# A selective scan between two mixing layers: three side jobs of TensorE move from behind the sums to behind the inputs

**Profiler page.** How to read it: one execution, slowest core, us unless ns; L and a number is a source line. 1 busy time by engine, 2 the same in 40 slices (tenths; PEclk the granted TensorE clock), 3 DMA queues, 4 the chain that set the end, 5 groups by cost and what they waited for, 6 DMA issues and landing times. The chain is left out here.

```text
span 3990.4 us, 101678 instructions
## 1 busy us (share of the span) xinstructions
PE 3514.1 (88%) x33256; PEld 2547.1 (64%) x33256; DVE 3359.2 (84%) x5317; ACT 2686.1 (67%) x5414; POOL 2668.7 (67%) x2449
## 2 busy tenths in 40 slices
PE   7358778889999999999999999999999999852768
PEld 6212235477777877877787777878777777640223
DVE  7969334089999999999999999999999999787850
ACT  5644368667777767777776777777777777555434
POOL 0011110089999999999998999999999999301111
PEclk9669789999999999999999999999999999885979
DMA  8226588642123112213212312211321111550735
GB/s 301 95 84 191 163 252 305 203 84 62 41 53 73 41 39 72 51 40 65 62 42 49 73 41 51 62 52 35 78 54 41 41 39 35 202 199 24 210 92 140
DMA packets 362412, 382.93 MB, mean 96 GB/s; under 512 B 80781, under 2 KB 212493, under 8 KB 361613
## 3 DMA queue, kind: packets, MB, share of 16 engines
q1 hardware_dynamic: 238494, 237.80, 21.0%
q10 hardware_dynamic: 123440, 138.96, 12.2%
HBM read 240.91 MB, written 135.79 MB: 94 GB/s over the span
## 5 line engine op out<-in xcount | busy, mean ns | idle before, releaser
L1557 POOL TENSOR_TENSOR scan_ch<-scan_hs,scan_c_bc 128x512 f32<-128x512 f32 x2048 | 2530.1, 1280 | 214.1 <-DMA scan_c_bc<-projected 127.2
L1518 DVE TENSOR_TENSOR_SCAN scan_hs<-scan_decay,scan_h_last,scan_bx 128x512 f32<-128x512 f32 x2048 | 2439.7, 1258 | 37.4 <-PE scan_bx L1600 34.5
L1381 ACT ACTIVATE scan_decay<-scan_neg_dt,scan_a_pos 128x512 f32<-128x512 f32 x2048 | 1405.6, 711 | 0.2 <-DVE scan_hs L1518 0.2
L1600 PE MATMUL scan_bx<-scan_b_diag,scan_u_time 64*128 64x128 f32 x16384 | 1200.0, 286 | 24.2 <-DVE scan_hs L1518 18.0
L1626 PE MATMUL scan_acc<-spare_spare,scan_ch 128*128 128x128 f32 x8192 | 1194.2, 283 | 19.2 <-POOL scan_ch L1557 9.5
L1600 PEld LDWEIGHTS scan_bx<-scan_b_diag,scan_u_time 64*128 64x128 f32 x16384 | 1004.3, 189 | 290.0 <-DVE scan_hs L1518 157.2
L1626 PEld LDWEIGHTS scan_acc<-spare_spare,scan_ch 128*128 128x128 f32 x8192 | 886.6, 141 | 261.9 <-POOL scan_ch L1557 87.5
L469 POOL TENSOR_TENSOR spare_spare<-spare_spare,ffn_const 128x16 f32<-128x16 f32 x4 | 11.6, 2895 | 454.3 <-DVE spare_spare L317 454.3
L1351 ACT ACTIVATE scan_ln1p<-scan_work 128x512 f32<-128x512 f32 x128 | 76.7, 599 | 313.4 <-PE scan_work L1577 313.4
L479 POOL TENSOR_TENSOR ffn_pre_blk<-ffn_const,ffn_ms 128x128 f32<-128x128 f32 x64 | 26.7, 420 | 345.3 <-PE ffn_xp L594 260.6
L610 PE MATMUL ffn_yp<-ffn_wb,ffn_xpT 128*128 128x512 f32 x512 | 246.4, 627 | 0.0
(11 more groups left out here) (212 smaller groups left out, 3581.4 us busy)
## 6 DMA issues: line engine op xcount, KB each, us to landing
carried_rows<-x_dram SPq DMA_DIRECT2D x32, 1024.0 KB, 6.7
x<-spare_spare ACTq DMA_DIRECT2D x128, 256.0 KB, 3.9
carried_rows<-x SPq DMA_DIRECT2D x32, 1024.0 KB, 7.2
normed<-project_xT ACTq DMA_DIRECT2D x8, 4096.0 KB, 19.1
spare_spare<-normed SPq DMA_DIRECT2D x128, 256.0 KB, 2.8
scan_x_blk<-x SPq DMA_DIRECT2D x128, 256.0 KB, 2.7
x<-scan_o_sb ACTq DMA_DIRECT2D x128, 256.0 KB, 2.2
ffn_rows<-x SPq DMA_DIRECT2D x32, 1024.0 KB, 6.4
```

The source lines that it names most:

```text
L1381: A.activation(decay[:, n % RSLOTS, :], neg_dt[:, j % 2, :], ACT.Exp, scale=a_pos[:, j % DT, n:n + 1]).then_inc(s["decay"], 1)
L1518: V.tensor_tensor_scan(hs[:, n % HSLOTS, :], decay[:, n % RSLOTS, :], bx[n // 2 % 2][:, n % 2::2], h_last[:, j % DT, n:n + 1], ALU.mult, A ...
L1557: POOL.tensor_tensor(ch[:, n % GSLOTS, :], hs[:, n % HSLOTS, :], c_bc[:, par, n, :], ALU.mult).then_inc(s["scaled"], 1)
L1600: mm = PE.matmul(bx[p % 2][:, first:first + P], u_time[rows, j % 2, a, :], b_diag[rows, par, p, a, :, :].rearrange("p t e -> p (t e)"), st ...
```

**Starting point.**

| what | value |
|---|---|
| median of 3 executions | 3980.28 us (3978.29 to 3993.36) |
| profiled execution: its own time | 3992.22 us |
| profiled execution: span | 3990.4 us |
| busy share of the span: PE, weight loads, DVE, ACT, POOL | 88%, 64%, 84%, 67%, 67% |
| mean granted TensorE clock over the span | 0.939 |
| scan of VectorE (L1518), 2048 instructions | 2439.7 us busy, 1258 ns each |
| product with C on GpSimd (L1557), 2048 | 2530.1 us busy, 1280 ns each |
| idle time of VectorE before its scans | 37.4 us, of which 34.5 us ended by PE's `make_inputs` (L1600) |

**Reference program.**

```python
x = x + 0.5 * ffn(layernorm(x))          # TOKENS = 2 x 2048, D = 2048
x = x + attn(layernorm(x))               # the scan: where the change acts
x = x + 0.5 * ffn(layernorm(x))

def attn(x):                             # x here is the layernorm's output
    A = -exp(A_log)                      # D_INNER 2048 x D_STATE 16
    xp = x @ x_proj_w.T                  # 64 columns for dt, 16 of B, 16 of C
    dt = softplus(dt_in @ dt_proj_w.T + dt_proj_b)
    dA = exp(dt[..., None] * A)
    dBx = dt[..., None] * B[:, :, None, :] * x[..., None]
    h = dA_t * h + dBx_t                 # step by step over 2048 tokens
    y = sum over the 16 states of h * C_t
    return y + D * x
```

**Change tried.** In TensorE's program of the scan the sum of state n is put last in its turn, and the three side jobs change places. `add_x` ran behind the sum of state 3, in front of the inputs of the couple made at n = 4; it now runs directly behind those inputs, in front of the sum of state 4. `turn_u` ran behind the sum of state 7, in front of the inputs made at n = 8; it now runs directly behind them, in front of the sum of state 8. `make_z` ran behind the sum of state 14; it now runs between the inputs made at n = 14 and that sum. No instruction is added or taken away, and all waits stay with their operations.

```diff
                     p = n // 2 + 2
                     if n % 2 == 0 and (p < COUPLES or left >= 1):
                         make_inputs(i, j + p // COUPLES, p % COUPLES)
-                    add(i, j, n)
-                    if n == 3:
+                    if n == 4:
                         add_x(i, j)
-                    if n == 7 and left >= 1:
+                    if n == 8 and left >= 1:
                         turn_u(i, j + 1)
                     if n == 14 and left >= 2:
                         make_z(i, j + 2)
+                    add(i, j, n)
 
             make_z(0, 0)
```

**Estimate beforehand.** The prediction took VectorE to bound the scan. A gain of 7 us in disturbed stretches less 3 us for later loads put the time 4 us off 3980, at 3976 us, range 3960 to 3988 us.

**After the run.** Run time stayed within half a per cent, up by 0.2%.

| | kernel before | changed kernel |
|---|---|---|
| median of 20 executions each | 3981.02 us (3972.91 to 3993.36) | 3988.64 us (3981.57 to 4000.17) |
| ratio, 95% interval | | 1.002 [1.0012, 1.0029] |

The change makes the kernel slower by about 7.6 us, 0.2%; the interval says 4.8 to 11.5 us. Single executions of one kernel lie 20 us and more apart, and the profiled one of before happened to be a long one (span 3990.4 us against 3986.6 us of the changed kernel). So the spans of the two profiles can't be compared; what can be is the length of an ordinary scan step, which in most of the steps repeats within some 20 ns.

A forecast was written before the change was run, and what follows sets the result against it.

The forecast's parts named there:

- can give such a stretch nothing: Ordinary scan stretches: VectorE, busy 199.78 of 200 us, is full, so TensorE's order can gain nothing there.
- in an ordinary step the inputs were in time already: Ordinary scan step: TensorE's inputs are ready before VectorE needs them, so bringing two couples earlier gains nothing there.
- an estimated 7 us in disturbed stretches: Disturbed scan stretches: two of eight couples of inputs come earlier, saving a quarter of VectorE's 27.8 us of input waits.
- allowed 3 us: Loads of normed tokens: x1's buffer comes free about 1 us later, costing 3 us over three late loads.
- The alternative of about 4005 us: Whole scan: later loads, more TensorE idling and clock dips grow 41 us of waits by over half; slower had chance 0.07.
- neither was to reach VectorE: ScalarE: turned u about 1 us later, dt product a little earlier; no effect on VectorE while decays run states ahead.

**Why the prediction was wrong.**

**The main cause.** The kernel took 3988.64 us after the change and 3981.02 us before, ratio 1.002 [1.0012, 1.0029]. In every one of the 128 scan steps VectorE waits for TensorE once, in front of the scan of state 4. That scan reads inputs (u times B, made for two states at a time into one of two PSUM buffers) at the end of a chain: the scan of state 15 frees the buffer of the couple for states 2 and 3; TensorE makes that couple, then the sum of state 14, the product for the next dt, the sum of state 15, the start of the new step's sum, and only then the couple for states 4 and 5. The chain was already 0.112 us too long (0.271 us in the last 31 steps, which belong to the scan's last pass, outside the loop). Moving the product for dt in front of the sum of state 14, directly behind inputs, made the wait 0.050 us longer, because a 512-wide product behind the 64-row products of the inputs took 0.963 us where behind a sum it took 0.862 us, and the sums gave back only 0.055 us of that, which leaves 0.046 of the 0.050 us. 0.050 us in 97 steps and 0.045 us in the last 31 are 6.2 us, inside the measured interval of 4.8 to 11.5 us. With the product for dt moved alone the step was the same as with the whole change (a median of 20.129 against 20.127 us); with the other two moves alone it was the old one (20.077 against 20.079 us), and the time 3979.75 us, ratio 0.9994 [0.9981, 1.0006] to the kernel before (3982.36 us over more executions).

Point by point:

1. The prediction took VectorE, busy 199.78 of 200 us in an ordinary stretch, for full, said that TensorE's order "can give such a stretch nothing" and that "in an ordinary step the inputs were in time already", and so put the cost of the new order there at nothing. This is the step that failed: the inputs for states 4 and 5 were late in every step, and the new order cost 0.050 us in each. The busy share hid the wait. On VectorE a scan's record that waits for nothing begins 0.083 us before the end of the one in front of it, so the first 0.083 us of a wait only takes away the overlap and leaves no idle time; the 0.112 us showed as 0.028 us. TensorE's order could give such a stretch something and could take something away: with the start of the sum moved out of the chain, in the changed kernel, the step fell to 19.942 us and the time to 3963.73 us, ratio 0.9957 [0.994, 0.9973] to the kernel before.

2. Two of a step's eight couples of inputs were to come earlier by at most 1.02 and 0.60 us, worth an estimated 7 us in disturbed stretches, those in which VectorE visibly stands still (191.21 of 200 us busy). They do come earlier, by 0.78 and 0.21 us: the couple for states 8 and 9 began 0.83 us behind the scan that frees its buffer, and 0.05 us behind it after the change; the one for states 12 and 13 0.26 us, and 0.05 us after. But before the change they were ready 0.87 and 0.83 us ahead of the scan that reads them, and the 7 us did not appear: with these two moves alone the difference lies within the noise. A gain of that size in the disturbed stretches isn't excluded by the interval (it reaches down to 0.9981, 7.6 us), but no run shows it.

3. For loads that start later, because x1's buffer comes free later, the prediction allowed 3 us. The three waits for late loads came to 11.0 us before and 10.0 us after, by one profile each, so no loss shows there. The alternative of about 4005 us by longer load waits and a lower clock did not come about: in the profiled stretch with the most waits the granted clock is 0.98 before and 0.97 after, and over whole executions of the changed kernel it is 0.936 to 0.942, against 0.939 in the profile before.

4. ScalarE was to get the turned u later and the product for dt a little earlier, and neither was to reach VectorE. Right as to ScalarE: its waits for the turned u rose from 155.1 to 333.4 us over the scan, those for the product for dt fell from 309.0 to 215.2 us, and no gap of VectorE in an ordinary step followed. But the prediction asked only what the move does to the reader of that product, not to what stands behind it on TensorE, and there lay the cost. The early product has a worth too, hidden as long as the longer wait covers it: with the start of the sum moved in the kernel before, dt became the next to wait, 0.057 us more in front of it, and the kernel took 3972.26 us; with the product for dt moved as well, that wait was gone, and it took 3963.73 us.

That the result is close to no difference was right by luck, for another reason than was given: a small loss in each step, 0.050 us that the sum left at nothing, and not a saving of 7 us and a loss of 3 us in disturbed stretches, neither of which showed. So the kernel became 0.2% slower where it was to be 0.1% faster. Of the 7.6 us measured, 6.2 are traced to the one gap; the rest lies within the interval and is not traced.

**What to carry to other kernels.**

With two buffers between two engines, write down for every group of inputs when its buffer came free and how long before its reader it was done. The place where the second number is least (0.05 us here, where the reader already waited; 0.83 us or more at the other seven) is where order counts, and every job ahead of it in the same queue is in the chain, whatever it is for. A busy share near 100% does not say that an engine is full: compare the distances from start to start of equal instructions, and look for the one that is longer at the same place in each round. Taking out of the chain a job that its end does not need (the start of the new step's sum, 0.53 us moved behind, no work saved) brought the changed kernel's step from 20.127 to 19.942 us, while bringing forward work that already had room left the step as it was (20.077 against 20.079 us). And a second wait, that of dt, was standing behind the first.

**What the runs showed of the hardware.**

The change from one kind of product to another costs TensorE time. Within a run of sums the instructions start 0.109 us apart; from the last product of the inputs (64 rows at a time) to the first sum, and back, it is 0.20 us, and behind inputs the first instruction of a 512-wide product takes 697 ns against 592 for its second, with the first one's weight load beginning together with it (0.002 us ahead) where behind a sum it begins 0.107 us ahead. Behind inputs a sum's first instruction, 128 wide, is followed by its second after 0.165 us instead of 0.109. So what stands directly behind the inputs pays, and a wide product pays 0.10 us where a sum pays 0.056; the difference, 0.044 us, is what the chain from the first inputs to the scan of state 4 grew by. Both orders change from inputs to other work and back equally often at the turn of a step, so only what stands directly behind the inputs differs.

The Trainium skill, page "TensorEngine Tiling (Array Packing)", section "Key Properties", says that a change of the tiling mode drains TensorE. If the 64-row products count as another mode than the rest, the records agree with it in that no weight load runs ahead across the change; that the drain is the cause was not isolated by a run of its own, only that the longer first instruction goes with the place: the product for dt has it wherever it stands behind inputs (median 644 ns over both instructions) and not elsewhere (593 ns).
